# Two layer norms per tile applied by VectorE instead of ScalarE, in a fused Mamba-2 and mixture-of-experts kernel

### Which function is being tuned?

```python
x = _layernorm(x + ssd_block(x))        # first norm, "ln1" in the kernel
x = _layernorm(x + small_moe(x))        # second norm, "ln2"
x = _layernorm(x + (x @ Wq.T @ x.T) @ x)
x = _layernorm(x + big_moe(x))
# _layernorm: (x - mean) / sqrt(var + 1e-5), over the 128 features
```

### What does the change do?

In the rounds ScalarE's two calls that applied the norms are gone. A new VectorE piece `ln_apply` does the same arithmetic as four operations on VectorE. For the first norm it is woven into the third group with one yield ahead of it, so that it comes behind the second tap of a convolution; for the second norm it is woven into the seventh group with four yields ahead, among five steps of the router. The last norm of the kernel stays on ScalarE.

```diff
--- before.py
+++ after.py
@@ -106,22 +106,22 @@
 )
 ACT_ROUND = (
     ((SPLIT, 0, 0), (SSD, 0, 1), (MOE, 6, 3)),
-    ((SSD, 1, 1), (FRONT, 0, 0), (FRONT, 1, 0), (MOE, 0, 2)),
+    ((SSD, 1, 1), (FRONT, 0, 0), (FRONT, 1, 0)),
     (),
     ((FRONT, 2, 0), (MOE, 1, 2)),
     ((SPLIT, 1, -1), (FRONT, 3, 0)),
     ((MOE, 3, 2), (FRONT, 4, 0)),
-    ((MOE, 4, 2), (TAIL, 0, 3), (FRONT, 5, 0)),
+    ((MOE, 4, 2), (FRONT, 5, 0)),
     ((MOE, 5, 2), (TAIL, 1, 3), (FRONT, 6, 0)),
 )
 DVE_ROUND = (
     ((SSD, 0, 1),),
     ((MOE, 7, 3), (SSD, 1, 1), (SSD, 8, 2)),
-    ((MOE, 8, 3), (SSD, 2, 1), (FRONT, 1, 0)),
+    ((MOE, 8, 3), (SSD, 2, 1), (FRONT, 1, 0), (SSD, 9, 2)),
     ((SSD, 3, 1), (FRONT, 2, 0)),
     ((SSD, 4, 1), (MOE, 10, 3), (FRONT, 3, 0), (MOE, 2, 2)),
     ((MOE, 11, 3), (SSD, 5, 1), (FRONT, 4, 0), (MOE, 3, 2)),
-    ((FRONT, 5, 0), (MOE, 4, 2)),
+    ((FRONT, 5, 0), (MOE, 4, 2), (MOE, 12, 3)),
     ((SSD, 6, 1), (MOE, 5, 2), (TAIL, 1, 3)),
 )
 POOL_ROUND = (
@@ -592,6 +592,8 @@
 
 
         LN_RES = 1
+        LAG1 = 1
+        LAG2 = 4
 
         def ln_stats(dve, k, t, src):
 
@@ -638,6 +640,18 @@
                                            scale=stats[k][t % len(stats[k])][2][:, c:c + 1],
                                            bias=shift[k][t % len(stats[k])][:, c:c + 1])
             ins.then_inc(s_norm[k], 1)
+
+        def ln_apply(dve, k, t, x, lag):
+
+            (_, _, rstd), sh = stats[k][t % len(stats[k])], shift[k][t % len(stats[k])]
+            for _ in range(lag):
+                yield
+            dve.wait_ge(s_ln[k][2], 4 * (t + 1))
+            for c in range(CH):
+                ins = nc.vector.tensor_scalar(x[:, c, :], x[:, c, :], rstd[:, c:c + 1], sh[:, c:c + 1],
+                                              ALU.mult, ALU.add)
+            ins.then_inc(s_norm[k], 1)
+            yield
 
         def twice(v):
             return v.unsqueeze(2).to_broadcast([P, CH, 2, NE])
@@ -1263,9 +1277,7 @@
             A, B = ps[6], ps[7]
 
             def moe(t, b, k):
-                if k == 0:
-                    ln_act(act, "ln1", t, x1[b])
-                elif k == 1:
+                if k == 1:
                     act.wait_ge(s_moe, 11 * t + E_XT)
                     if t >= 1:
                         act.wait_ge(s_moe, 11 * (t - 1) + E_H3)
@@ -1286,9 +1298,7 @@
                     S.activation(gT[:], A[0:4 * NE, :], ACT.Copy).then_inc(s_moeA, 1)
 
             def tail(t, b, k):
-                if k == 0:
-                    ln_act(act, "ln2", t, x2)
-                else:
+                if k == 1:
                     act.wait_ge(s_tail, 2 * t + (1 if t < LATE else 2))
                     S.activation(x2T[:, t, :], ps[4 if t < LATE else 5][:, :], ACT.Copy).then_inc(s_x2T, 1)
 
@@ -1531,6 +1541,8 @@
                     st.inc(V.tensor_tensor(x1[b][:], ps4[4], x_sb[:], ALU.add))
                     yield
                     yield from ln_stats(dve, "ln1", t, x1[b])
+                elif k == 9:
+                    yield from ln_apply(dve, "ln1", t, x1[b], LAG1)
 
             def moe(t, b, k):
                 if k == 2:
@@ -1568,6 +1580,8 @@
                 elif k == 11:
                     s_ln["ln2"][0].begin(t, LN_RES)
                     yield from ln_stats(dve, "ln2", t, x2)
+                elif k == 12:
+                    yield from ln_apply(dve, "ln2", t, x2, LAG2)
 
             route_a = [None]
```

### What did one profiled run look like?

The page is one execution under the profiler, slowest core; times in us unless marked ns, Lnnn a source line. Parts: engine busy times, 40 slices in busy tenths (PEclk is TensorE's granted clock), DMA queues, the critical chain, the costliest instruction groups (busy, mean ns, idle before and its releaser), DMA issues.

```text
span 652.7 us, 9115 instructions
## 1 busy us (share of the span) xinstructions
PE 509.4 (78%) x2615; PEld 407.5 (62%) x2615; DVE 417.5 (64%) x1183; ACT 370.5 (57%) x736; POOL 296.8 (45%) x366
## 2 busy tenths in 40 slices
PE   4775779898989898988567598899998988978300
PEld 2654567777777777877445476677886766766200
DVE  4829788888878787387432258867675667654214
ACT  4244646656666564345130455888887777976204
POOL 0223644353635443244776103877203784125745
PEclk9566988979888989669686799999999998989755
DMA  7033516060506050040111444588776898897532
GB/s 244 24 117 105 186 34 212 10 212 9 195 10 210 11 192 28 4 146 1 41 42 54 156 149 141 196 258 293 255 257 226 223 259 232 213 233 218 161 122 104
DMA packets 37632, 94.41 MB, mean 145 GB/s; under 512 B 9984, under 2 KB 10464, under 8 KB 36208
## 3 DMA queue, kind: packets, MB, share of 16 engines
q1 hardware_dynamic: 33488, 85.31, 41.8%
q0 software_dynamic: 4096, 8.53, 4.2%
HBM read 67.93 MB, written 32.95 MB: 155 GB/s over the span
## 4 chain that ended last, share of the span: by engine, by line
PE 47%; DVE 14%; POOL 13%; issue 8%; ACT 8%; DMA 8%; SPq 1%; DVEq 0%; ACTq 0%; POOLq 0%
PE ps L982 5%; PE ps L422 5%; PE ps L424 4%; PE ps L423 4%; DMA stage<-w_split 3%; PE ps L920 3%; PE ps L888 3%; POOL xs L1908 3%; POOL x_sorted L1889 2%; ACT x L637 2%; PE ps L1120 2%; PE ps L909 2%; POOL y_back L1896 2%; PE ps L1117 2%; DVE acc L1443 2%
## 5 line engine op out<-in xcount | busy, mean ns | idle before, releaser
L1889 POOL DMA_INDIRECT x_sorted<-x,pos x64 | 63.6, 993 | 21.4 <-issue 18.5
L1693 DVE TENSOR_TENSOR x_lo<-acc,x_hi 128x512 fp32r<-128x512 f32 x60 | 41.1, 687 | 45.3 <-ACT x_hi L1350 45.3
L422 PE MATMUL ps<-wst,stage 128*128 128x512 f32 x120 | 51.8, 432 | 13.6 <-DMA stage<-w_split 13.6
L1443 DVE SCALAR_TENSOR_TENSOR acc<-raw,convw_sb,acc 128x512 f32<-128x512 f32 x72 | 58.1, 809 | 6.5 <-ACT raw L1216 5.2
L637 ACT ACTIVATE x<-x,shiftln,rstdln 128x128 f32<-128x128 f32 x80 | 32.9, 488 | 36.7 <-POOL shiftln L631 36.7
L424 PE MATMUL ps<-wst,stage 128*128 128x512 f32 x120 | 48.6, 405 | 0.0
L423 PE MATMUL ps<-wst,stage 128*128 128x512 f32 x120 | 48.6, 405 | 0.0
L982 PE MATMUL ps<-Wu_sb,h 128*128 128x128 f32 x256 | 44.3, 326 | 2.7 <-DVE h L1557 2.7
L1346 ACT ACTIVATE acc<-ps,bsel 128x512 f32<-128x512 f32 x60 | 42.2, 703 | 6.9 <-PE ps L424 6.9
L982 PEld LDWEIGHTS ps<-Wu_sb,h 128*128 128x128 f32 x256 | 39.0, 231 | 7.0 <-DVE h L1557 3.5
L1896 POOL DMA_INDIRECT y_back<-xT_sb,dc x32 | 31.4, 982 | 25.4 <-DMA dc<-y_where 17.2
(11 more groups left out here) (282 smaller groups left out, 1548.4 us busy)
## 6 DMA issues: line engine op xcount, KB each, us to landing
stage<-w_split SPq DMA_DIRECT2D x60, 512.0 KB, 5.0
w_split<-wst SPq DMA_DIRECT2D x8, 1024.0 KB, 10.3
xg<-x_sorted SPq DMA_DIRECT2D x30, 264.0 KB, 4.2
x_sorted<-in_pad SPq DMA_DIRECT2D x6, 1056.0 KB, 8.5
rows<-decay_rows SPq DMA_DIRECT2D x8, 512.0 KB, 5.4
y_compact<-z SPq DMA_DIRECT2D x11, 256.0 KB
y_back<-z SPq DMA_DIRECT2D x9, 256.0 KB, 2.3
wraw<-in_w1T SPq DMA_DIRECT2D x8, 256.0 KB, 9.2
```

Source lines behind the costliest of these rows:

```text
L422: pe.matmul(dst, a_hi, b_hi, start=start, stop=False)
L1443: s_tap.inc(V.scalar_tensor_tensor(out=a, in0=raw[:, i, k:k + TILE], scalar=convw_sb[:, i, k:k + 1], in1=a, op0=ALU.mult, op1=ALU.add))
L1693: V.tensor_tensor(h1_lo[i], h1[i], h1_hi[i].bitcast(F32), ALU.subtract).then_inc(s_hlo, 1)
L1889: L.indirect_dma_start(xs_d[b][:, :], bass.IndirectOffsetOnAxis(ap=pos[b][:, k, c:c + 1], axis=0), x3[b][:, c, :], None).then_inc(s_scat, 16)
```

### How long did it take before?

| | before |
|---|---|
| median of 3 runs | 649.29 us (646.97 to 651.95) |
| profiled execution, its own time | 654.42 us |
| its span | 652.7 us |
| TensorE matmul busy | 509.4 us (78%) |
| VectorE busy | 417.5 us (64%) |
| ScalarE busy | 370.5 us (57%) |
| GpSimd busy | 296.8 us (45%) |
| chain that ended last | TensorE 47%, VectorE 14%, GpSimd 13%, ScalarE 8% |
| all applies of norms on ScalarE, line 637, 128x128 | 96, median 0.48 us |

### Faster or slower?

Slower: a run takes 0.84% more time than it did.

The change made the kernel slower by 0.8%: 654.81 us (652.52 to 662.46, 12 runs) against 649.43 us (646.97 to 653.85, 12 runs), ratio 1.0084, 95% interval 1.0059 to 1.011. A second comparison, with a second trace of each kernel, gave the same: 653.42 against 648.33 us, ratio 1.0084, interval 1.0050 to 1.0118.

The account below looks back on a forecast made before the run. TensorE was taken to set the rounds' pace, with a 2.3 us hole each round. Rounds +2 to +3.5 us, first norm zero and drain -1.5 us summed to about +1.5: 650.5 us, range 645 to 657.

Parts of the forecast that it names:

- the drain: Last rounds, VectorE idle: each of the last tile's two norms takes 0.9 instead of 1.65 us, together -1.5 us.
- The hole grows: TensorE's idle time before the second norm: VectorE ends it at 191.98 us, ScalarE at 191.68, so about 0.3 us more.
- The cost of a round: Longer hole plus up to 0.3 us lost at the output product: 0.3 to 0.6 us, six rounds, +2 to +3.5 us.
- The gate just fits: GpSimd's gate moves from 193.09 to about 194.0 us, before the output product at 194.68; up to 0.3 us lost.
- The first norm costs nothing: After the tap VectorE runs 0.9 us later, but its 1.22 us idle before the next sum absorbs this: zero.
- The other side: Half-price operations, VectorE reaching the second norm 0.8 us sooner in eight rounds: 642 us; faster by over 1% had chance 0.12.

### Why was the prediction right in its range and short in its sum?

**The cause.** The kernel got 0.8% slower (649.43 to 654.81 us), and its middle rounds show why: the second norm now stands in VectorE's queue behind work that ran beside it before, and TensorE waits for it. TensorE stands idle once a round until the second layer norm of a tile is applied. ScalarE ended it beside VectorE's router steps; VectorE can only begin it behind them. The hole went from 2.31 to 2.80 us and the round from 33.5 to 34.5 us. With the second norm alone on VectorE the round took 34.51 us and the time was 656.06 us (ratio 1.0150, interval 1.0099 to 1.0200); with the first alone the round took 33.45 us and the time was 650.66 us (1.0069, 0.9994 to 1.0143), which by itself does not tell a loss from none. So the cause is shown for the round. The rounds are cut at the operation that adds a tile's part to G, the sum that linear attention needs; the middle rounds are the four between its first and its fifth occurrence. In two pairs of traces they make 4.0 and 4.3 us of the spans' 4.3 and 5.3, but the pieces before and behind them differ by several us from one trace to another.

**The range and the sum.** Measured were +5.4 us, forecast about +1.5, so the range of 645 to 657 us held the result near its upper end. The sum was short in the rounds and short in the saving of the drain, which are errors of opposite sign, and it had no term for the stretches that scatter; that they leave the time inside the range is in part luck. The forecast's middle round, busy 24 of every 27 us, is not that of the traces: in both traces of the kernel before it takes 33.4 to 33.5 us, of which TensorE is busy 30.6 to 30.7.

**The hole grows: right.** The forecast said +0.3 us, since VectorE would reach the norm behind its fifth router step. It did, within 0.02 us: from the copy of the logits to the start of that step 9.44 us passed, 9.42 before. Measured +0.49 us, since four operations took 1.11 us and not the 0.9 taken from the statistics' row. The forecast counted six such rounds, and the two holes after the middle rounds grew alike, by 0.48 us (0.51 to 0.99) and 0.57 (2.31 to 2.88).

**The cost of a round: the step that failed.** The sum gave 0.3 to 0.6 us a round; the four steady rounds show 1.0 to 1.1. It priced the wait alone and held TensorE's own busy time fixed. The idle time grew by 0.51 us (2.80 to 3.31), as the range had it, and the busy time for the same instructions by 0.58 us (30.64 to 31.22; 0.50 from the first trace of the kernel before). The granted clock, 0.90 to 0.94 in the rounds before, is 0.89 or 0.90 in every round after. The busy time goes with the hole: 30.64, 30.64, 30.72 and 30.84 us a round in four traces with the 2.31 us hole, 31.22 us in all three with the 2.8 us hole.

**The clock behind the hole: not settled.** A group of four transposes of the next tile, just behind the hole, took 1.06 us (TensorE at 1.2 GHz, granted clock 0.50) in all of the twelve middle rounds with the 2.8 us hole; with the 2.31 us hole it did so in nine of sixteen, and took 0.60 us (2.4 GHz, granted clock 1.00) in the other seven. The Trainium skill, "TensorE: Matmul & The Clock Gate", Part 1, says that the array falls back to half rate when it idles and that activity brings it back; that these 21 of 28 groups behind a hole ran at half rate agrees in kind. That the longer hole lowered the clock is argued from these rounds and not settled. With four unused operations added to VectorE and the norm left on ScalarE, the hole stayed at 2.31 us, yet the group took 1.06 us in four of four rounds. With the norm three router steps earlier the hole was 2.15 us and the group took 0.60 us in four of four rounds, yet another wait of 0.54 us came, the half rate fell later in the round, and the busy time stayed at 31.21 us. With the skip product moved forward too, the hole was again 2.15 us and the group took 1.02 to 1.06 us in three of four.

**The gate just fits: right.** Moved back by 1.0 us, GpSimd's gate, on which the output product waits, ended 1.05 us before that product began, and there was no wait.

**The first norm costs nothing: right for the round.** With this norm alone on VectorE the round is that of before, 33.45 us; VectorE's wait for TensorE behind it fell from 1.22 to 0.62 us, which took it up.

**The drain: the norms' saving too large, the stretch's too small.** The forecast took 1.5 us off the last rounds for the last tile's two norms. They fell from 1.65 to 1.24 and 1.11 us, together 0.95 us. But from the middle rounds to the last sum of G (the last tile's) the changed kernel was 2.9 us shorter in one pair of traces and 4.6 in the other, more than these norms explain; 1.2 and 3.4 us of it fell ahead of the last tile's norms. In all nine traces that stretch took 97.4 to 100.2 us with the second norm on VectorE and 99.5 to 103.2 with it on ScalarE; why stays open.

**The other side.** The strongest rival was that the operations come at half the price and VectorE reaches the norm 0.8 us sooner. Four took 1.11 us, above the 0.9 estimated, and VectorE did not come sooner at all (9.44 us from the logits against 9.42).

**What else was thinkable.** VectorE's load alone does not make the longer round: four such operations in the same place, with the norm left on ScalarE, made it 33.68 us; the time, 649.73 us, at a ratio of 1.0046 (0.9996 to 1.0095), leaves open whether the load costs something outside the rounds. Moving the norm forward in VectorE's queue did not repair the round (34.40 us; time 652.41 us): the skip product and GpSimd's gate then arrived 0.54 us late, and with the skip product forward too, the last router step held ScalarE and the output product by 0.50 us. That last order took 647.50 us, as the kernel before (ratio 0.9989, interval 0.9955 to 1.0023), though its rounds were 34.1 to 34.8 us; why the time fell more than its rounds is open. So the length of the middle rounds does not settle the time alone.

**What stays open.** Up to the first sum of G, which follows the first tile's second norm, the traces scatter: 126 to 130 us in four with that norm on ScalarE, 128 to 136 in five with it on VectorE. One of the five has no changed operation in that stretch but for its last microseconds (134.28 us), and the same kernel gave 135.77 and 128.23, so this was not put down to the change. Behind the last sum of G (361.7 to 372.6 us), where no run changes an operation, the nine traces took 280.6 to 288.1 us, the shortest with the norm and the skip product both moved forward, the longest in the first trace of the kernel before. A difference of a few us between two spans says little there; the mean of the middle rounds repeats within 0.1 us.

### What carries over to other kernels?

An operation that is a third cheaper on another engine is worth nothing if it must stand in that engine's queue behind work that ran beside it before: compare the times at which it would end, not its durations. Where one engine feeds the bottleneck by several paths, moving one piece forward moves the wait to the next. When a wait of TensorE changes, price its busy time too: here half a microsecond more idle a round came with as much more busy time. And take a second trace of each kernel before explaining a stretch by the change: one kernel reached the same point at 128.2 and at 135.8 us.

### What did the runs show of the hardware that was not expected?

A VectorE step on 32 elements a partition took 1.28 us while GpSimd's gate of 1.81 us ran beside it, where its like takes 0.18 to 0.19 us; when the order of the queue put another step, of 4 elements, beside the gate, that one took 1.23 us instead of 0.16. Both step and gate read two tensors from SBUF. The Trainium skill, "SBUF — State Buffer", section "SBUF: two separate sides", says that VectorE operations with two SBUF inputs and GpSimd share one pair of ports, which whoever starts first holds for its whole instruction; these rows agree, and this stall is a part of the queue that the second norm stood behind.

Four multiply-adds over 128x128 took 1.11 us on VectorE, more than statistics over the same shape (0.86 us for four).
